# Output projection ahead of the value products, and other work at the stage borders, in a four-stage transformer kernel

**Trace summary.** The page is one execution under the profiler, slowest core; times in us unless marked ns, Lnnn a source line. Parts: engine busy times, 40 slices in busy tenths (PEclk is TensorE's granted clock), DMA queues, the critical chain, the costliest instruction groups (busy, mean ns, idle before and its releaser), DMA issues. The chain is left out here.

```text
span 1771.4 us, 49900 instructions
## 1 busy us (share of the span) xinstructions
PE 1640.7 (93%) x18426; PEld 1348.5 (76%) x18426; DVE 1180.0 (67%) x2552; ACT 1062.9 (60%) x2335; POOL 492.6 (28%) x493
## 2 busy tenths in 40 slices
PE   3798998978999999699999999999999999899998
PEld 2677777755888888578888888888888888778565
DVE  5678777747434443577777778777787778766333
ACT  3689888843222222377777777777777777566122
POOL 2577767724000000111111111111111111126566
PEclk9799999978999999799999999999999999999999
DMA  6000000013000000320000000000000000023442
GB/s 173 8 8 6 7 6 6 6 54 143 1 0 0 0 0 1 117 72 17 13 9 15 15 15 9 13 15 15 15 7 15 15 15 14 3 60 131 135 121 79
DMA packets 68039, 59.82 MB, mean 34 GB/s; under 512 B 16763, under 2 KB 63999, under 8 KB 67329
## 3 DMA queue, kind: packets, MB, share of 16 engines
q1 hardware_dynamic: 62688, 46.26, 9.0%
q0 software_dynamic: 5280, 12.61, 2.2%
HBM read 42.03 MB, written 18.65 MB: 34 GB/s over the span
## 5 line engine op out<-in xcount | busy, mean ns | idle before, releaser
L1466 POOL TENSOR_TENSOR c_pn<-c_prob,c_rden 128x256 f32<-128x256 f32 x128 | 78.6, 614 | 645.0 <-DVE c_rden L1412 645.0
L1283 PE MATMUL c_b_out<-c_wm,c_pc 128*128 128x256 f32 x1536 | 215.3, 289 | 0.1
L1391 DVE TENSOR_REDUCE c_ssq<-c_sq 128x4 f32<-128x512 f32 x256 | 169.5, 680 | 53.0 <-ACT c_sq L1322 44.2
L1233 PE MATMUL c_b_q<-c_wq,c_xT 128*128 128x512 f32 x768 | 202.7, 399 | 0.0
L1283 PEld LDWEIGHTS c_b_out<-c_wm,c_pc 128*128 128x128 f32 x1536 | 189.8, 188 | 11.8 <-issue 0.2
L1233 PEld LDWEIGHTS c_b_q<-c_wq,c_xT 128*128 128x128 f32 x768 | 145.9, 190 | 35.7
L644 POOL TENSOR_TENSOR a_probT<-a_probT_f,a_probT 128x1024 f16<-128x1024 f32 x64 | 136.2, 2128 | 76.9 <-ACT a_probT L429 74.7
L868 ACT ACTIVATE b_sg<-b_gate 128x512 f32<-128x512 f32 x64 | 38.3, 599 | 191.8 <-PE b_gate L806 191.7
L1335 ACT ACTIVATE c_qkT<-c_b_t,c_gain 128x512 f32<-128x512 f32 x128 | 88.0, 688 | 107.7 <-PE c_b_t L1244 107.7
L1244 PE MATMUL c_b_t<-ident_sb,c_qk 128*128 128x128 f32 x1024 | 134.5, 274 | 5.4 <-DVE c_qk L1396 5.2
L1227 PE MATMUL c_b_k<-c_wk,c_xT 128*128 128x512 f32 x384 | 122.4, 427 | 2.2 <-POOL c_xT L1461 2.2
(11 more groups left out here) (294 smaller groups left out, 4110.9 us busy)
## 6 DMA issues: line engine op xcount, KB each, us to landing
expert_rows_in<-blank_row SPq DMA_DIRECT2D x39, 128.5 KB, 2.8
d_ring<-expert_rows_in SPq DMA_DIRECT2D x39, 128.5 KB, 2.2
x_sb<-in_x SPq DMA_DIRECT2D x4, 1024.0 KB, 9.1
c_ctx_k<-in_ctx SPq DMA_DIRECT2D x64, 64.0 KB, 2.3
token_base<-x_sb SPq DMA_DIRECT2D x8, 512.0 KB, 3.0
a_ctx<-in_ctx SPq DMA_DIRECT2D x32, 64.0 KB, 1.8
next_weights<-in_L_xattn_Wo SPq DMA_DIRECT2D x1, 2048.0 KB, 8.1
next_weights<-in_L_xattn_Wq SPq DMA_DIRECT2D x1, 2048.0 KB, 11.7
```

The source lines that it names most:

```text
L1233: mm = pe.matmul(b_q[:, :], xT[a][:, k * P:(k + 1) * P], wq[b][:, k, cols], start=(m == 0), stop=(m == 3 * KD - 1))
L1283: mm = pe.matmul(b_out[:, 0:D], pc[a][:, ch.c % 2, h, :], wm[b][:, ch.c * CH + h, :], start=(ch.c == 0 and h == 0 and m == 0), stop=(ch.c ...
L1391: dve.tensor_reduce(ssq[:, i * CH:(i + 1) * CH], sq[:, i, :].rearrange("p (h d) -> p h d", d=HD1), AX.X, ALU.add).then_inc(s["ssq_done"], 1)
```

**Starting point.**

| what | value |
|---|---|
| median of 3 runs | 1773.14 us (1770.28 to 1774.1) |
| the profiled execution's own time | 1773.19 us |
| its span in the trace | 1771.4 us |
| TensorE matmuls busy | 1640.7 us (93%) |
| VectorE busy | 1180.0 us (67%) |
| ScalarE busy | 1062.9 us (60%) |
| GpSimd busy | 492.6 us (28%) |
| first attention, stretch 120 to 300 us: TensorE, VectorE, ScalarE, GpSimd busy | 162.90, 140.52, 159.49, 129.99 us |
| granted TensorE clock in that stretch | 0.92 |
| GpSimd instructions in that stretch | 105 |

**Task.**

```python
x = x + attention0(layernorm(x), ctx, pos)   # 32 heads of 8, rotary, 64 queries x 64 keys per batch row, @ Wout + bout
x = x + ffn0(layernorm(x))                   # Hadamard transforms, silu(x @ W_gate.T) * (x @ W_up.T), @ W_down.T
x = x + attention1(layernorm(x), ctx)        # 16 heads of 128, rmsnorm of q and k, softmax, @ Wo
x = x + experts1(layernorm(x))               # router, one of 8 experts per token, and a shared expert
...
# attention0, per batch row:
q = rope((x @ Wq).reshape(b, n, 32, 8)); k, v = split(ctx @ Wkv); k = rope(k)
w = softmax(einsum('bqhd,bkhd->bhqk', q, k) / sqrt(8))
out = einsum('bhqk,bkhd->bqhd', w, v).reshape(b, n, 256) @ Wout + bout
```

**Change tried.** In the first attention's `even(t)` on TensorE, `project_output(t - 3)` moves in front of `weigh_values(t - 2, slot, 1)`, and `transpose_inputs(t + 2, slot)` moves from `odd` to `even`, in front of the scores. In the first two stages all but the last four tiles' statistics are aggregated before the stage's last steps. In the feed-forward stage the first token transposes wait for 2 scaled weight banks in place of 8, and the scaling and splitting of the down weights moves into the first group of tokens. In the second attention's preparation ScalarE casts both halves of the query weights first, VectorE splits them first, and GpSimd's split of the key weights waits for that.

```diff
--- before.py
+++ after.py
@@ -153,6 +153,7 @@
             return halves[:, slot, 0, HH * h:HH * (h + 1), 3, part]
 
         AHEAD, BEHIND = 3, 3
+        EARLY = T - 4
 
         @block.sync
         def _(sp):
@@ -338,18 +339,18 @@
                     stack_heads(t, slot, 0)
                 if real(t - 3):
                     transpose_output(t - 3, 1 - slot)
+                if real(t + 2):
+                    transpose_inputs(t + 2, slot)
                 both_scores(t, 0, t - 1, 1)
+                if real(t - 3):
+                    project_output(t - 3)
                 if real(t - 2):
                     weigh_values(t - 2, slot, 1)
-                if real(t - 3):
-                    project_output(t - 3)
 
             def odd(t, slot):
                 if real(t):
                     stack_shifted(t, slot, 0)
                     stack_heads(t, slot, 1)
-                if real(t + 2):
-                    transpose_inputs(t + 2, slot)
                 if real(t):
                     project_values(t, slot)
                 both_scores(t, 1, t, 0)
@@ -583,6 +584,12 @@
                 have(dve, s["bout_added"], t + 1)
                 dve.tensor_tensor(x_sb[:, t, :], b_vo[:, D:2 * D], x_sb[:, t, :], ALU.add).then_inc(s["res_done"], 1)
 
+            def early_statistics(i):
+
+                dve.wait_ge(s["stat_done"], EARLY)
+                for t in range(i * EARLY // 2, (i + 1) * EARLY // 2):
+                    dve.bn_aggr(mv[:, t, :], stats[:, t, :]).then_inc(s["mv_done"], 1)
+
             def row_stats(t):
                 have(dve, s["res_done"], t + 1)
                 dve.bn_stats(stats[:, t, :], x_sb[:, t, :]).then_inc(s["stat_done"], 1)
@@ -614,12 +621,14 @@
                     centres(t)
                 if isinstance(t, int) and 0 <= t < PARTS - 1:
                     first_stats(t + 1)
+                if isinstance(t, int) and T <= t < T + 2:
+                    early_statistics(t - T)
                 if isinstance(t, int) and t == PARTS - 1:
                     dve.wait_ge(s["first_mv"], T)
 
             steps(dve, even, odd)
             dve.wait_ge(s["stat_done"], T)
-            for t in range(T):
+            for t in range(EARLY, T):
                 dve.bn_aggr(mv[:, t, :], stats[:, t, :]).then_inc(s["mv_done"], 1)
             dve.wait_ge(s["mv_done"], T)
 
@@ -720,6 +729,7 @@
                  "xln_done", "xT_done", "xT_high", "xT_split", "gate_done", "up_done", "silu_done", "h_done",
                  "h_high", "h_split", "down_done", "res_done", "stat_done", "mv_done", "sign_set")
         s = {n: sem("b_" + n) for n in names}
+        EARLY = T - GT
         W_BANKS = 2 * KD * 2
         D_BANKS = FT // 2
         block = stack.enter_context(nc.Block())
@@ -784,7 +794,7 @@
             def transpose_tokens(g):
                 have(pe, s["xln_done"], GT * (g + 1))
                 if is_first(g):
-                    have(pe, s["wH_scaled"], W_BANKS)
+                    have(pe, s["wH_scaled"], KD)
                 have(pe, s["xT_split"], KD * g)
                 for k in range(KD):
                     for i in range(GT):
@@ -849,10 +859,9 @@
                 have(act, s["wH_scaled"], n + 1)
                 cols = slice(c * BANK, (c + 1) * BANK)
                 act.copy(w_hi[:, kc, cols], w_sc[:, kc, cols]).then_inc(s["w_high"], 1)
-            def high_down():
-                for f in range(FT):
-                    have(act, s["d_scaled"], f + 1)
-                    act.copy(d_hi[:, f, :], dT[:, f, :]).then_inc(s["d_high"], 1)
+            def high_down(f):
+                have(act, s["d_scaled"], f + 1)
+                act.copy(d_hi[:, f, :], dT[:, f, :]).then_inc(s["d_high"], 1)
 
             def high_tokens(g):
                 have(act, s["xT_done"], g + 1)
@@ -871,6 +880,9 @@
                         if f == 1:
                             have(act, s["down_done"], 2 * g)
                         act.copy(hT_hi[:, f - 1, :], hid[:, (f - 1) % 2, :]).then_inc(s["h_high"], 1)
+                    if is_first(g) and 0 < f <= FT // 2:
+                        high_down(2 * f - 2)
+                        high_down(2 * f - 1)
 
             def group(g):
                 gates(g)
@@ -878,7 +890,6 @@
                     high_tokens(g + 1)
 
             high_tokens(0)
-            high_down()
             groups(act, group)
 
         @block.vector
@@ -928,15 +939,19 @@
                 dve.scalar_tensor_tensor(out=dT[:, f, :], in0=dH[:, 1, f, :], scalar=sign_dp[:, f:f + 1], in1=dscale_row[:, :],
                                          op0=ALU.mult, op1=ALU.mult).then_inc(s["d_scaled"], 1)
 
-            for f in range(FT):
-                if f % 4 == 0:
-                    scale_up_gate(6 + f // 4)
-                scale_down(f)
+            scale_up_gate(6)
+            scale_up_gate(7)
 
             def low_tokens(g):
                 for k in range(KD):
                     have(dve, s["xT_high"], KD * g + k + 1)
                     dve.tensor_tensor(xT_lo[:, k, :], b_x[k][:, :], xT_hi[:, k, :].bitcast(F32), ALU.subtract).then_inc(s["xT_split"], 1)
+
+            def early_statistics(f):
+                if f == 0:
+                    dve.wait_ge(s["stat_done"], EARLY)
+                for t in range(min(GT * f, EARLY), min(GT * (f + 1), EARLY)):
+                    dve.bn_aggr(mv[:, t, :], stats[:, t, :]).then_inc(s["mv_done"], 1)
 
             def hidden(g):
                 for f in range(FT + 1):
@@ -946,6 +961,11 @@
                         have(dve, s["up_done"], n + 1)
                         have(dve, s["h_split"], n - 1)
                         dve.tensor_tensor(hid[:, f % 2, :], b_up[f % 2][:, :], sg[:, f % 2, :], ALU.mult).then_inc(s["h_done"], 1)
+                    if is_first(g) and f < FT // 2:
+                        scale_down(2 * f)
+                        scale_down(2 * f + 1)
+                    if isinstance(g, int) and g == G - 1 and f < FT:
+                        early_statistics(f)
                     if f > 0:
                         have(dve, s["h_high"], n)
                         dve.tensor_tensor(hT_lo[:, f - 1, :], hid[:, (f - 1) % 2, :], hT_hi[:, f - 1, :].bitcast(F32), ALU.subtract).then_inc(s["h_split"], 1)
@@ -1078,11 +1098,10 @@
                 act.preload_act_table_set("natural_log_exp_and_others")
                 norm_scales(act, mv, T, rstd, eps_col, lnv, s["rstd_done"])
                 act.wait_ge(shared["attention1_in"], 16 * 4)
+                for k in range(KD):
+                    act.copy(wq[0][:, k, :], wq_raw[:, k, :]).then_inc(s["wq_high"], 1)
                 act.copy(wk[0][:, :], wk_raw[:, :]).then_inc(s["wk_high"], 1)
-                act.copy(wq[0][:, 0, :], wq_raw[:, 0, :]).then_inc(s["wq_high"], 1)
                 for n in range(MB):
-                    if n == MB // 2:
-                        act.copy(wq[0][:, 1, :], wq_raw[:, 1, :]).then_inc(s["wq_high"], 1)
                     have(act, s["m_done"], n + 1)
                     act.copy(product(wm[0], n), banks[(n + 4) % 8][:, :]).then_inc(s["m_high"], 1)
 
@@ -1100,10 +1119,9 @@
                 normalise(dve, 1, 1)
                 dve.wait_ge(s["g_in"], 32)
                 dve.tensor_tensor(gain[:, 0:1], gain[:, 0:1], gain[:, 1:2], ALU.mult).then_inc(s["g_set"], 1)
-                low_queries(0)
+                for k in range(KD):
+                    low_queries(k)
                 for n in range(MB):
-                    if n == MB // 2 + 1:
-                        low_queries(1)
                     have(dve, s["m_high"], n + 1)
                     dve.tensor_tensor(product(wm[1], n), banks[(n + 4) % 8][:, :], product(wm[0], n).bitcast(F32), ALU.subtract).then_inc(s["m_split"], 1)
 
@@ -1113,6 +1131,7 @@
                 pool.memset(shared["blank"][:, D:ROW].bitcast(U32), T * P).then_inc(s["blanked"], 1)
                 pool.wait_ge(s["blanked"], 1)
                 pool.wait_ge(shared["attention1_in"], 16 * 4)
+                pool.wait_ge(s["wq_split"], KD)
                 pool.wait_ge(s["wk_high"], 1)
                 pool.tensor_tensor(wk[1][:, :], wk_raw[:, :], wk[0][:, :].bitcast(F32), ALU.subtract).then_inc(s["wk_split"], 1)
```

**Estimate beforehand.** The prediction took ScalarE to bound the first attention's repeated tiles when TensorE runs at full clock. Tiles +18 us and borders -12.4 us summed to about +6 us: slower, 1779 us, range 1766 to 1791.

**Effect.** The kernel needs nearly the same time, 0.42% less.

The changed kernel takes 1765.33 us (median of 18 executions, 1758.67 to 1769.08). The kernel before, run beside it, took 1772.12 us (1767.12 to 1775.95). The ratio is 0.9958, with a 95% interval of 0.9949 to 0.9967: faster by about 0.4%.

The account below looks back on a forecast made before the run.

Parts of the forecast that it names:

- The wait: First attention's even half: with the projection in front, value products and ScalarE's cast of the probabilities come about 0.9 us later.
- The step that failed: First attention's tiles: about 9 of 21 at the lower clock, mean loss 0.6 us, over 29 tiles +18 us.
- the input transposes only fill a gap: First attention, in front of the even scores: moving the transposes gains nothing, since the odd scores wait for ScalarE anyway.
- The borders: Stage borders: earlier aggregations, feed-forward token transposes and second attention's preparation together give -12.4 us.
- The feed-forward preparation: Feed-forward's start: token transposes no longer wait 4.92 us for weight scalings; GpSimd's weight split then limits, about 3 us stay.
- the second attention's: Second attention's preparation: GpSimd's long subtraction moved back and both query splits pulled ahead, counted as 4.5 us.
- the aggregations: Two stage borders: 28 of 32 statistics aggregations move into waits, giving 1.9 us at each border.
- the last tiles: Last tiles before the border: the residual coming earlier gives about 1.1 us.
- The way to the other side that was named: First attention: filled gap keeps TensorE's clock up, tiles of 10.4 us lose only 3 us, borders give 12: 1764 us.

**Why the prediction was wrong: the lower clock left nearly all tiles.**

The forecast was slower, 1779 us, with 1766 to 1791 as its range; the kernel became faster, 1765.33 us. Point by point:

- **The wait was seen, and its own length sized well.** The forecast said that ScalarE's cast of the probabilities, which overwrites what the value products of the tile before read, would come about 0.9 us later once the projection stands in front of these products. In the profile after, the cast waits 0.93 us in each tile. A tile at the full clock became 0.7 us longer by it, 10.3 us in place of 9.6. With a second buffer for the probabilities, and nothing else changed, the kernel took 1744.71 us in place of 1765.33: the wait costs 20.6 us.
- **The step that failed: that some 9 of 21 tiles would still run partly at the lower clock, so that the loss is 0.6 us a tile and 18 us in all.** In the kernel before, the granted clock between 120 and 300 us was 0.92: 9 of 21 tiles had a stretch at 1.2 GHz, in which the projection took 1.95 us and not 1.13, and such tiles took some 11.1 us beside 9.6. The 10.3 us that the forecast took for one tile was the mean of the two. After the change the clock is 1.00 there, and the tiles take 10.2 to 10.5 us. With the projection alone moved the clock was 0.99 and the time 1765.32 us, so its move was enough for this. Over 21 tiles the mean rose only from 10.25 to 10.34 us: (299.4 - 84.2) / 21 and (301.3 - 84.2) / 21, between the starts of the same two row maxima of VectorE. Each fast tile lost 0.7 us, but each slow one gained about as much. In the last tiles less was gained: from the end of these 21 tiles to VectorE's last row maximum in the first attention the kernel before took 63.5 us and the changed one 68.4 us, with two tiles of 11.1 and 11.4 us and a clock of 0.91 between 300 and 340 us. With both moves in the tiles undone, and the new stage borders kept, the kernel took 1758.48 us: the moves cost 6.9 us (the intervals allow 0 to 13), not 18.
- **That the input transposes only fill a gap and count for nothing was right in the sum, but by luck.** With the transposes moved, and the projection left behind the products, the kernel took 1744.33 us, 14.2 us less than with neither move: the clock stayed at 1.00 between 120 and 300 us, and every tile there took 9.6 to 9.7 us. With the projection moved and the transposes left in their old place it took 1765.32 us, the same as with both. So the transposes have a price of their own; beside the projection's move, which already held the clock at 0.99, it didn't show.
- **The borders came out near the 12.4 us of the forecast, in part by chance**: with the borders alone, 1758.48 us beside 1770.88 of the kernel before, with an interval of 9 to 19 us. In the profile of the changed kernel the pieces there give 14.8 us. The feed-forward preparation gave 5.2 us where 3 was counted, the second attention's 5.0 where 4.5 was counted, the aggregations 1.84 us at each of two borders (1.9), and the last tiles 0.9 us (1.1). With the borders alone the two preparations gave 4.5 and 4.3 us, and the last tiles gave nothing: that gain came only in the runs with the projection moved. VectorE's two normalisations in the second attention's preparation took 4.67 us beside a GpSimd subtraction of 4.55 us, and 0.72 us when that ran later. This agrees with the Trainium skill, SBUF — State Buffer, section "SBUF: two separate sides", which says that one of the two engines can hold the port pair that they share for a whole instruction, while the other is blocked.
- **The way to the other side that was named came close in time, 1764 us, and had the clock right; its reason is enough, but not needed.** It said that the filled gap in front of the even scores keeps the clock up. With the transposes alone moved into this gap the clock was 1.00. With the projection alone moved the gap stayed, 0.6 to 0.9 us in 16 of 17 tiles, as in the kernel before, and the clock was 0.99 against 0.92. The 3 us that it counted for all tiles were 6.9 us.

**The main cause of the measured outcome** is thus twofold. The stage borders alone give 12.4 us (1758.48 us beside 1770.88). In the first attention the projection's move trades a stretch at the lower clock in 9 of 21 tiles for a wait of ScalarE of 0.93 us in every tile, and the tiles give back 6.9 us of it (1765.33 us). With a second buffer, and so without the wait, the same order took 1744.71 us: the change in the tiles could have been a gain.

What the engine did before the clock fell can be read from TensorE's windows of the kernel before, here 1.2 us each (columns: stretch, length, matmuls busy and their number, granted clock, DMA share, GB/s):

```profile
core 0: us, PE busy (x), PEclk, DMA share, GB/s
...
203.00:204.20 1.20, 0.84 (x10) 1.00 0.00 0
204.20:205.40 1.20, 0.77 (x64) 1.00 0.00 0
205.40:206.60 1.20, 1.14 (x65) 1.00 0.00 0
206.60:207.80 1.20, 1.20 (x4) 0.51 0.00 0
207.80:209.00 1.20, 1.20 (x10) 0.50 0.00 0
209.00:210.20 1.20, 1.20 (x11) 0.57 0.00 0
210.20:211.40 1.20, 1.15 (x67) 1.00 0.01 1
```

From 202.56 to 206.46 us TensorE ran only transposes, score products of 64 columns and value products of 18, with a wait of 0.62 us in front of the scores; then the clock was at half until close to 210.2 us. In the next tile the same instructions, with a wait of 0.81 us, were followed by a projection of 1.13 us, at the full clock: so this stretch doesn't always bring the fall. With the transposes put into this stretch the clock was 1.00 between 120 and 300 us; with the projection put into its middle it was 0.99, and 0.96 without ScalarE's wait. How long TensorE waits for the copied queries doesn't explain the fall, since it waited longer where the clock stayed up (22.8 us between 120 and 300 us in the changed kernel, 13.4 us in the kernel before) and least with the transposes alone moved (7.8 us), where it stayed up as well; which property of the order does was not isolated.

**What to carry to other kernels.**

A share of tiles at the lower clock isn't a constant of the kernel: a forecast that moves TensorE's work should give the tile at the full clock and at the lower one separately, and a chance to each mix, before it multiplies by the number of tiles. When an instruction moves behind another, look for who waits for its end: here a second buffer for one array was worth 20.6 us. Two changes of order made at once can hide each other, so each is worth a run alone: the better of these two alone took 1744.33 us, and both together 1765.33.

**What the runs showed of the hardware that was not expected.**

- Between 120 and 300 us the granted clock was 0.92 in the kernel before, with TensorE 90% busy (162.90 of 180 us), and 1.00 in the changed kernel, with TensorE 86% busy (153.96 of 180 us). Part of the 162.90 us is the lower clock's own doing: the same projection took 1.95 us there and 1.13 us at the full clock. Nor does the busy share order the runs: with the transposes alone moved it was 93% (167.33 of 180 us) at clock 1.00. The Trainium skill, TensorE: Matmul & The Clock Gate, section "What's actually happening", puts the lower level down to an idle engine. In these traces the clock fell although no wait of TensorE in this stretch was longer than 0.9 us, and here the measurement decides.
- Moving three transposes of 128 columns by a few microseconds, without a change in the work, was worth 14.2 us of 1758 us: between 120 and 300 us the clock went from 0.92 to 1.00, and tiles of 9.6 and about 11 us became tiles of 9.6 us.
